# A decoder layer with a state-space scan: one scan plan over all chunks, fronts and out projections planned beside it

**Trace summary.** How to read it: one execution, slowest core, us unless ns; L and a number is a source line. 1 busy time by engine, 2 the same in 40 slices (tenths; PEclk the granted TensorE clock), 3 DMA queues, 4 the chain that set the end, 5 groups by cost and what they waited for, 6 DMA issues and landing times. The chain is left out here.

```text
span 4050.3 us, 34403 instructions
## 1 busy us (share of the span) xinstructions
PE 3397.8 (84%) x9150; PEld 1615.2 (40%) x9150; DVE 2702.0 (67%) x3343; ACT 2097.9 (52%) x4806; POOL 2484.2 (61%) x1101
## 2 busy tenths in 40 slices
PE   7667898697959898998868899899867889999968
PEld 3223433342424345543334344454324335454444
DVE  4785688668775988257884888447884787642253
ACT  5543644565465557455566557464456657532232
POOL 2886499649972998137991898317993597620000
PEclk9889999798979998999989999899888989999978
DMA  4433344334433553234432444224442343312100
GB/s 171 136 121 103 126 162 160 104 124 153 152 117 97 166 160 119 78 100 153 158 133 70 160 157 133 89 91 141 151 148 76 126 148 115 127 64 81 60 0 21
DMA packets 220828, 481.24 MB, mean 119 GB/s; under 512 B 31836, under 2 KB 32220, under 8 KB 220380
## 3 DMA queue, kind: packets, MB, share of 16 engines
q1 hardware_dynamic: 220636, 479.04, 36.0%
HBM read 468.98 MB, written 9.96 MB: 118 GB/s over the span
## 5 line engine op out<-in xcount | busy, mean ns | idle before, releaser
L1114 POOL TENSOR_TENSOR hb<-hb,bc 128x1024 f32<-128x1024 f32 x512 | 1227.0, 2399 | 110.8 <-issue 54.2
L1104 POOL TENSOR_TENSOR hb<-dtu,bc 128x1024 f32<-128x1024 f32 x481 | 1136.2, 2363 | 169.9 <-PE ps L1828 69.9
L1168 ACT ACTIVATE ps<-dt,a_neg 128x512 f32<-128x512 f32 x1024 | 695.2, 691 | 770.2 <-DVE hb L1483 767.7
L1724 PE MATMUL ps<-fT,wden 128*128 128x512 f32 x2304 | 1034.3, 602 | 45.0 <-DVE res L1554 13.1
L1724 PEld LDWEIGHTS ps<-fT,wden 128*128 128x128 f32 x2304 | 439.5, 193 | 612.1 <-issue 605.1
L1483 DVE TENSOR_TENSOR_SCAN hb<-ps,state,hb 128x512 f32<-128x512 f32 x512 | 626.7, 1266 | 23.5 <-POOL hb L1104 12.9
L1483 DVE TENSOR_TENSOR_SCAN hb<-ps,hb 128x512 f32<-128x512 f32 x512 | 593.8, 1204 | 20.1 <-POOL hb L1104 15.6
L1811 PE MATMUL ps<-wden,hm 128*128 128x512 f32 x1024 | 486.9, 625 | 92.2 <-DVE res L1554 57.1
L1724 PE MATMUL ps<-xnT,wmix 128*128 128x512 f32 x1024 | 472.4, 612 | 93.1 <-DVE se L1596 53.4
L1828 PE MATMUL ps<-hb,ident 128*128 128x512 f32 x608 | 347.2, 682 | 115.8 <-POOL hb L1114 115.6
L1129 POOL TENSOR_TENSOR dtu<-dt,u 128x1024 f32<-128x1024 f32 x32 | 75.5, 2360 | 536.3 <-issue 465.2
(11 more groups left out here) (259 smaller groups left out, 4057.8 us busy)
## 6 DMA issues: line engine op xcount, KB each, us to landing
bc<-bc_dram SPq DMA_DIRECT2D x1024, 256.0 KB, 3.6
wden<-in_w SPq DMA_DIRECT2D x192, 512.0 KB, 3.6
wmix<-in_w_mix SPq DMA_DIRECT2D x96, 512.0 KB, 3.5
watt<-in_w_qof SPq DMA_DIRECT2D x26, 512.0 KB, 4.4
xm<-in_x SPq DMA_DIRECT2D x8, 1024.0 KB, 5.4
res<-in_x SPq DMA_DIRECT2D x8, 1024.0 KB, 7.0
wden<-in_w_qof SPq DMA_DIRECT2D x16, 512.0 KB, 3.5
out<-res SPq DMA_DIRECT2D x8, 1024.0 KB, 4.3
```

Source lines behind the costliest of these rows:

```text
L1104: TTn(hb[:, k % 4], dtu[:, :, :], bc[:, 0, k % 3].unsqueeze(1).broadcast_to([P, 2, CH]), ALU.mult).then_inc(s.s1_ready, 1)
L1114: TTn(hb[:, k % 4], hb[:, k % 4], bc[:, 1, k % 3].unsqueeze(1).broadcast_to([P, 2, CH]), ALU.mult).then_inc(s.s3_done, 1)
L1168: A_(dst, dt[:, p % 2, jj], ACT.Exp, scale=a_neg[:, j, n:n + 1]).then_inc(full_of(key), 1)
L1724: ins = M(dst, a, b, start=start and n == 0, stop=stop and n == len(pairs) - 1)
```

**Starting point.**

| | before |
|---|---|
| time, median of 3 runs | 4051.16 us (4042.74 to 4054.78) |
| span of the profiled execution | 4050.3 us |
| PE busy | 3397.8 us (84%) |
| DVE (VectorE) busy | 2702.0 us (67%) |
| POOL (GpSimd) busy | 2484.2 us (61%) |
| ACT (ScalarE) busy | 2097.9 us (52%) |
| DMA | 481.24 MB, mean 119 GB/s |

**Reference program.**

```python
def _mamba(x, ...):                      # x: rms-normed input
    xz = x @ in_proj_w.T                 # 512 -> 2 * 1024
    u, z = jnp.split(xz, 2, axis=-1)
    u_act = silu(causal_conv4(u) + conv_b)
    dt_r, Bm, Cm = jnp.split(u_act @ x_proj_w.T, [32, 48], axis=-1)   # 16 states
    dt = softplus(dt_r @ dt_proj_w.T + dt_proj_b)
    dA = exp(dt[..., None] * -exp(A_log))            # per channel, per state
    dBu = dt[..., None] * Bm[..., None, :] * u_act[..., None]
    h_t = dA_t * h_{t-1} + dBu_t                     # the scan over time
    y = sum_n(h_n * C_n) + u_act * D
    return (y * silu(z)) @ out_proj_w.T
h = x + _mamba(rmsnorm(x)); h = h + (silu(hn @ w1.T) * (hn @ w2.T)) @ w3.T, hn = rmsnorm(h)
x = layernorm(x + h)
x = layernorm(x + cross_attention(x, ctx))   # 16 heads, 64 keys, learned temperature per head,
                                             # from statistics over a whole sequence
x = layernorm(x + ffn(x))                    # base product plus top-2 of 8 low-rank experts
```

**Patch.** Stream `m` becomes the scan alone: 512 steps of 8 chunks in one list, with the preparing multiply of the next pair (`du`), the sums and the gates. Fronts and out projections become a new stream `f` in small units: the fronts of chunks 0 and 1, then for each c the out projection of c in two halves (`ou`, each half reading all four weight blocks) and the front of c+2. All of `f`, as well as the dt, takes its banks from the shared banks 4 to 7; banks 0 to 3 belong to the scan until it ends. All sums over states are one VectorE add of 1024 elements; `dve_first`, which gave every second multiply by B of chunk 0 to VectorE, and the identity matmuls are gone. `xnT`, `u` and `proj` have two copies; a new tile `stage` holds the input and the convolution's scratch, and the convolution accumulates in its PSUM bank. The state buffers `hb` are 3 for 4, the broadcast rows in use of `bc` 2 for 3, and the multiply by B runs 1 step ahead for 2. The two transposes scale first on ScalarE and then transpose, in place of a matmul with a scaled diagonal. DMA issues follow one list sorted by planned times. The compiler's scratch for dynamic DMA is set to 64.

```diff
+HB, AHEAD, BC = 3, 1, 2
 def front(c):
-    got = [("turn_in", c)] + [("conv", c, i) for i in range(JB + 2)]
-    got += [("proj", c), ("dt", c, 0), ("dt", c, 1), ("sp1", c, 0), ("sp1", c, 1), ("sp2", c, 0), ("sp3", c, 0),
-            ("sp2", c, 1), ("sp3", c, 1), ("sp4", c, 0), ("sp4", c, 1), ("du", c, 0)]
+    got = [("norm", c), ("xs", c)] + [("tin", c, n) for n in range(KC)]
+    for i in range(JB + 2):
+        got += [("cv", c, i)] if i < JB else []
+        got += [("cvu", c, i - 2)] if i >= 2 else []
+        got += [("cva", c, i)] if i < JB else []
+    return got + [("proj", c)]
+
+def f_plan():
+    got = front(0) + front(1)
+    for c in range(CHUNKS):
+        for h in range(2):
+            got += [("ou", c, h, q) for q in range(PAIRS)] + [("out", c, 2 * h), ("out", c, 2 * h + 1)]
+        got += [("rms", c), ("hs", c)] + [("to", c, n) for n in range(KC)]
+        got += front(c + 2) if c + 2 < CHUNKS else []
     return got
...
 def m_plan():
-    got = [("norm", 0)] + front(0)
-    for c in range(CHUNKS):
-        got += scan(c) + end_and_front(c)
-    return got + [("bo", CHUNKS - 1)]
+    got, last = [("du", 0, 0)], CHUNKS * STEPS - 1
+    for g in range(last + 1):
+        got.append(("step", *step_of(g)))
+        if g % NS == NS - AHEAD - 1 and g < last - NS:
+            got.append(("du", *pair_of(g // NS + 1)))
+        if g:
+            got.append(("sum", *step_of(g - 1)))
+        if g and g % NS == 0:
+            got.append(("gate", *pair_of(g // NS - 1)))
+    return got + [("sum", *step_of(last)), ("gate", CHUNKS - 1, PAIRS - 1)]
...
-RING_F, DENSE_BANKS = (0, 1, 2, 3), (4, 5, 6, 7)
-WORK = {"w": 176.0, "x": 176.0, "s": 103.0, "y": 304.0}
+SCAN_BANKS, DENSE_BANKS = (0, 1, 2, 3), (4, 5, 6, 7)
+WORK = {"x": 1534.0, "w": 127.4, "s": 422.9, "y": 661.5, "f": 650.3}
...
-YSLOTS, MSLOTS = 3, 3
+YSLOTS, FSLOTS = 3, 2
...
-        xm = sb("xm", [P, TT, DM])
-        xnT = sb("xnT", [P, KC, CH])
-        u = sb("u", [P, JB, CH])
+        stage = sb("stage", [P, 2056])
+        xnT = sb("xnT", [P, 2, KC, CH])
+        u = sb("u", [P, 2, JB, CH])
         dt = sb("dt", [P, 2, 2, CH])
         dtu = sb("dtu", [P, 2, CH])
-        hb = sb("hb", [P, 4, 2, CH])
-        bc = sb("bc", [P, 2, 3, CH])
+        hb = sb("hb", [P, HB, 2, CH])
+        bc = sb("bc", [P, 2, BC, CH])
...
-                elif kind == "sum" and c:
+                elif kind == "sum":
                     n = c * STEPS + i
                     dve.wait_ge(s.s3_done, n + 1)
...
-                    if both:
-                        V.tensor_tensor(ps[:, 2:4], ps[:, 2:4], hb[:, i % 4], ALU.add).then_inc(s.sum_done, 1)
-                    else:
-                        V.tensor_tensor(ps[:, 2], ps[:, 2], hb[:, i % 4, 0], ALU.add).then_inc(s.sum_done, 1)
+                    V.tensor_tensor(ps[:, 2:4], ps[:, 2:4], hb[:, n % HB], ALU.add).then_inc(s.sum_done, 1)
...
-                elif kind == "sum":
-                    p, n = divmod(i, NS)
-                    if dve_sums(c, p):
-                        continue
-                    for jj in (1,) if c else (0, 1):
...
-                        ins = M(dst, ident[:, :], hb[:, i % 4, jj], start=False, stop=n == NS - 1)
```

More of the change, by code:

```diff
@@ L49, in dve_first @@
[L49 to L78, removed]
@@ L96, in l_plan, with sp_plan @@
+def sp_plan(c, j):
+    return [("dt", c, j), ("sp1", c, j), ("sp2", c, j), ("sp3", c, j), ("sp4", c, j)]
+def l_plan():
+    got = sp_plan(0, 0) + sp_plan(0, 1)
+    for n in range(CHUNKS * PAIRS):
+        c, p = pair_of(n)
+        for j in (2 * p, 2 * p + 1):
+            got += [("z", c, j), ("zt", c, j), ("zg", c, j)]
+        if n + 1 < CHUNKS * PAIRS:
+            c, p = pair_of(n + 1)
+            got += sp_plan(c, 2 * p) + sp_plan(c, 2 * p + 1)
     return got
@@ L112, in y_plan @@
         got += swiglu(c) + [("var", c, t) for t in range(TT)] + [("rstd", c)] + [("scale", c, t) for t in range(TT)]
-        got += [("turn", c, c4) for c4 in range(KC)] + [("query", c, c4) for c4 in range(KC)]
+        got += [("turn", c, c4) for c4 in range(KC)] + [("query", c, c4) for c4 in range(KC)] + [("bo", c, t) for t in range(TT)]
     return got
@@ L257, in parts, with part @@
     b, last, got = c // 2, TT - 1, []
-    def part(eng, us, *after, takes=(), gives=(), late=0.0):
-        got.append((eng, us, after, None, late, takes, gives))
+    def part(eng, us, *after, takes=(), gives=(), name=None):
+        got.append((eng, us, after, name, takes, gives))
     def mine():
         return (u, len(got) - 1)
-    if kind == "key":
+    if kind == "norm":
+        part(ACT_, 5.2, ("x_load", c), ("hs", c - 2))
+        part(DVE, 0.2, mine())
+    elif kind == "xs":
+        part(ACT_, 3.2, ("norm", c))
+    elif kind == "tin":
+        part(PE, 0.65, ("xs", c), takes=(("xt", c, i),))
+        part(ACT_, EV, mine(), ("z", c - 2, JB - 1), gives=(("xt", c, i),))
+    elif kind == "cv":
+        part(PE, 4 * MM, ("tin", c, KC - 1), ("f_load", F_FIRST.get(u)), takes=(("u", c, i),))
+    elif kind == "cva":
+        part(ACT_, 1.6, ("cv", c, i), ("tin", c, KC - 1), ("cva", c, i - 2))
+        part(DVE, 2.24, mine())
+    elif kind == "cvu":
+        part(ACT_, EV, ("cva", c, i))
+        part(DVE, 0.68, mine(), gives=(("u", c, i),))
+    elif kind == "proj":
+        part(PE, 8 * MM, ("cvu", c, JB - 1), ("f_load", F_FIRST.get(u)), takes=(("x", c),))
+        part(ACT_, EV, mine(), ("dt", c - 2, JB - 1), gives=(("x", c),))
+    elif kind == "du":
+        part(POOL, 2.35, ("sp4", c, 2 * i), ("sp4", c, 2 * i + 1), ("s1", *step_of((c * PAIRS + i) * NS - 1)))
+    elif kind == "step":
+        g, total = c * STEPS + i, CHUNKS * STEPS
+        for n in range(AHEAD + 1) if g == 0 else (g + AHEAD,) if g + AHEAD < total else ():
+            at = step_of(n)
+            part(POOL, 2.35, ("du", *pair_of(n // NS)), ("sum", *step_of(n - HB)), ("bc_load", at[0]), name=("s1", *at))
+        for n in (0, 1) if g == 0 else (g + 1,) if g + 1 < total else ():
+            at = step_of(n)
+            for jj in range(2):
+                part(ACT_, 0.68, ("scan", *step_of(n - 1), jj), ("sp4", at[0], 2 * (at[1] // NS) + 1), name=("exp", *at, jj))
+        if c % 2 == 0:
+            part(ACT_, 0.2, ("scan", c, i, 1), name=("saved", c, i))
+        if i % NS == 0:
+            part(ACT_, 1.4, ("gate", *pair_of(g // NS - 1)), name=("yp", c, i // NS))
+        for jj in range(2):
+            part(DVE, 1.25, ("s1", c, i), ("exp", c, i, jj), name=("scan", c, i, jj))
+        part(POOL, 2.35, ("scan", c, i, 1), ("saved", c, i), name=("s3", c, i))
+    elif kind == "sum":
+        part(DVE, 1.3, ("s3", c, i), ("yp", c, i // NS))
+    elif kind == "gate":
+        part(DVE, 1.5, ("zg", c, 2 * i + 1), ("sum", c, NS * i + NS - 1))
+    elif kind == "ou":
+        part(PE, 4 * MM, ("gate", c, PAIRS - 1), ("res_load", c), ("f_load", F_FIRST.get(u)),
+             takes=(("out", c, 2 * i), ("out", c, 2 * i + 1)) if u[3] == 0 else ())
+    elif kind == "out":
+        part(DVE, EV, ("ou", c, i // 2, PAIRS - 1), ("res_load", c), gives=(u,))
+        part(ACT_, 0.9, mine())
+        part(POOL, 1.3, mine())
+    elif kind == "rms":
+        part(ACT_, 1.6, *(("out", c, n) for n in range(TT)))
+        part(DVE, 0.2, mine())
+    elif kind == "hs":
+        part(ACT_, 3.2, ("rms", c))
+    elif kind == "to":
+        part(PE, 0.65, ("hs", c), ("query", c - 1, KC - 1), takes=(("ft", c, i),))
+        part(ACT_, EV, mine(), gives=(("ft", c, i),))
+    elif kind == "key":
@@ L299, in parts @@
     elif kind == "w3a":
-        part(DVE, EV, ("w3", *key), gives=(("w3", *key),))
+        part(DVE, EV, ("w3", *key), ("out", c, u[3]), gives=(("w3", *key),))
     elif kind == "var":
@@ L367, in parts @@
     elif kind == "woa":
-        part(DVE, EV, ("wo", *key), ("bo", c), gives=(("wo", *key),))
+        part(DVE, EV, ("wo", *key), ("bo", *key), gives=(("wo", *key),))
+    elif kind == "bo":
+        part(POOL, 1.3, ("turn", c, KC - 1))
     elif kind in ("lg", "hh"):
@@ L420, with f_weights @@
 YW_FIRST, YW_SRC, YW_RELEASE = y_weights()
-YSLOTS, MSLOTS = 3, 3
-W_X, W_Z, W_O, W_END = 4, 5, 9, 13
+YSLOTS, FSLOTS = 3, 2
+W_Z, W_O = 4, 8
+def f_weights():
+    first, src, release = {}, [], []
+    for u in f_plan():
+        kind, c = u[0], u[1]
+        if kind == "cv" and u[2] % 2 == 0:
+            first[u] = len(src)
+            src.append(u[2] // 2)
+            release.append((("u", c, u[2] + 1), ("cv", c, u[2] + 1)))
+        elif kind == "proj":
+            first[u] = len(src)
+            src.append(None)
+            release.append((("x", c), u))
+        elif kind == "ou":
+            first[u] = len(src)
+            src.append(W_O + u[3])
+            release.append((u, u))
+    return first, src, release
+F_FIRST, F_SRC, F_RELEASE = f_weights()
 def loaded_after():
@@ L432, in loaded_after @@
             got[("load", u)] = YW_RELEASE[n - YSLOTS][1]
+    for u, n in F_FIRST.items():
+        if n >= FSLOTS:
```

(114 more changed lines are left out.)

560 lines of the change are left out of this document (218 added, 342 removed), and 5 rows, old and new, of the table PHASE.

**Predicted.** The prediction took the kernel as bound by turns: GpSimd's steps and pauses before, VectorE, closely followed by TensorE, after. Chunk 0's 390 us plus 2790 us end the scan at 3180; plus 490 and 10, about 3680 us, range 3450 to 3930.

**Effect.** Faster: a run takes 9.3% less time than it did.

| | before | after |
|---|---|---|
| time, median | 4052.97 us (4042.74 to 4057.54, 4 runs) | 3670.09 us (3667.46 to 3680.54, 4 runs) |
| ratio after / before | | 0.9067, 95% interval 0.9048 to 0.9086 |
| span of the profiled execution | 4050.3 us | 3668.2 us |
| PE busy | 3397.8 us | 3004.8 us |
| DVE busy | 2702.0 us | 2788.1 us |

The kernel takes 9.3% less time. The page of the changed kernel has these rows for the engines and the scan; they answer to the earlier trace rows. L1080 is now the multiply by C, L1070 that by B, L1435 the sum over states. In these rows `POOL` is GpSimd, `DVE` VectorE, `ACT` ScalarE and `PE` TensorE.

What follows compares the result with a forecast made beforehand.

Steps and rivals of the forecast that it cites:

- GpSimd sets the pace in a scan, the pauses are its waits for the front and for the out projection: Inside chunks, GpSimd's two multiplies, 2399 and 2363 ns, pace each step; between chunks it waits some 112 us at seven boundaries.
- The amounts moved: Whole kernel: TensorE falls from 3397.8 to 3030 us; VectorE gains 172 us for sums, less some 40 for returned multiplies.
- VectorE comes later than TensorE and sets the scan's end, 2400 us at 0.83 to 0.88: Scan after chunk 0: VectorE's other 2400 us of work, at 0.83 to 0.88 busy, need 2790 us, ending at 3180 us.
- TensorE gives nearly the same, 2740 us behind 390 us: From 390 us to the scan end: TensorE's 2465 us of work at 0.90 busy need some 2740 us.
- Chunk 0 until 390 us: Kernel start: chunk 0 takes until 390 us, with 300 us of VectorE work, as no dense work exists yet.
- The tail, 490 us and 10 more: After the last step: 490 us as before, plus 10 us for dense work left over.
- The way to the other side, four shared banks and shallower buffers at 7.1 us a step: Scan: engines' fixed orders wait for each other, scan ends at 3715 us, kernel at 4205 us; slower had chance 0.14.

**Why the prediction was right, and where its reasoning was not.**

The forecast was 3680 us (3450 to 3930), measured were 3670.09 us. The main cause of the gain is that the scan no longer stops between chunks: the seven stretches from the last step of one chunk to the first of the next shrank from 888 to 37 us. With this undone, each front again behind the previous out projection, the sums left on VectorE and the order planned anew for it, seven stretches of 973 us in all came back and the kernel took 4128 us, with TensorE 339 us less busy than before the change. How much of the 851 us is kept depends on TensorE's load too: with part of SwiGLU's products done twice, 203 us more on TensorE, the kernel took 3866 us, 196 us more than the changed one. With 240 of the 304 matmuls for sums back on TensorE it took 3950 us, though that run also waited 301 us inside chunks in an order planned anew. So the freed TensorE alone brings nothing in time, while the merged scans with most of the sums on TensorE bring some 104 of the 383 us.

- **GpSimd sets the pace in a scan, the pauses are its waits for the front and for the out projection.** Right. The undisturbed step is about 4.6 us in both kernels, two multiplies of 2.36 us, and the pauses went.
- **The amounts moved.** TensorE was put at 3030 us, measured 3004.8. VectorE was put at some 2834 us (172 more, 40 less), measured 2788.1. The sums came out as expected, 624.3 us for 627; the term that was too small was the 40 us for the 31 first multiplies of chunk 0 that went back to GpSimd, which had taken 64.6 us. The remaining 18 us lie in small operations, `sdev<-mv,sdev` for one, 18.3 us before and 8.0 after for the same 22.
- **VectorE comes later than TensorE and sets the scan's end, 2400 us at 0.83 to 0.88.** This is the step that failed. Its number was near (last step at 3180 us, measured 3154), but with VectorE's sums cut from 512 to 8 columns, 501 us off VectorE, the last step came only 8 us earlier. A busy share read from the fullest stretches of the old trace gave a likely length, not a cause. That the forecast came within 10 us is in part luck: this wrong step was 26 us late, and the tail was put 14 us too short.
- **TensorE gives nearly the same, 2740 us behind 390 us.** Its work from 430 to 3156 us was 2397.6 us, for 2465 put there, and its share 0.88, for the 0.90 assumed. This bound is real in one direction: 203 us more on TensorE, in products that no step of the scan waits for, cost 196 us. In the other it is not alone: with a part of the same products left out, 159 us less, the kernel took 50 us less.
- **What the merged order costs was missing from the sum.** The steps grew from 2590 to 3018 us, and were 2635 us again with the fronts put back between the scans. In two stalls that were followed through the trace, units of the front, the out projection and the attention stand ahead of the scan's units in ScalarE's one fixed order. In the one of 20 us at 1218 us the exponentials stood behind the norm of the next front, and that norm 3.71 us behind its input's load; in the other, of 18 us, the saving of the state (a copy of the scan's last column) stood behind 16 exponentials of the attention. GpSimd's waits for that saving grew from 37.8 to 219.1 us, its largest wait in the new scan; no run relieved ScalarE, so for the other stalls the cause is argued and not shown. The excess of the step distances over 6 us is 639 us in the changed kernel, and about the same, 644 and 625 us, with VectorE or TensorE relieved. The Trainium skill says on the page "TensorE: Matmul & The Clock Gate", part "Part 2: What happens when you issue a matmul", that of the engines only TensorE reorders, and it only the weight loads; the trace agrees: VectorE stood idle for 14.22 us ahead of a reciprocal of that norm, and took nothing from behind it.
- **Chunk 0 until 390 us.** Its last step started at 428 us: the first came 15 us later than before, and nine long distances hold another 37 us. VectorE was busy 266 of the 330 us from 100 to 430, TensorE 95.
- **The tail, 490 us and 10 more.** Measured 514.
- **The way to the other side, four shared banks and shallower buffers at 7.1 us a step.** It did not come: a step takes 6.0 us on average (3018 us over 504 distances). For the two broadcast buffers the trace speaks plainly: GpSimd waited 2.1 us for the load of a B row, where it had waited 62.8 us with three. With three state buffers GpSimd waited 107.0 us in all for a sum to free one. Whether a fourth buffer would give these back was not tried.

The Trainium skill's page "Perfetto Trace Analysis", section "Optimization Strategy", says that a kernel whose most contended engine changes over time can gain by interleaving its regimes. The trace agrees: dense work that ran while GpSimd stood, and scans that ran while TensorE had room, now share the time, 0.88 busy on TensorE and 0.81 on GpSimd (2210 of 2726 us), for 0.84 and 0.71 in the kernel before from 84 to 3561 us.

**What to carry to other kernels.**

When two regimes are merged, look at what each engine has left in the merged stretch, not at what it had in either. Here TensorE's load was worth little while the pauses stood (151 us less gave 23 us); once they were gone, 203 us more cost 196 us, and 159 us less gave 50. And a gain that matches a moved load to within 10 us is no proof: undo each part alone.

In a fixed order per engine, a unit of another stream that is at work or waits for a load stops all that stands behind it. After a merge, count the step distances that are longer than the steady pace. If they do not move when an engine's load is cut evenly, look at what stands ahead of the late unit in each of them. Whether another order would remove them was not tried here.

When work is taken off TensorE, look at its granted clock before you count the gain: twice here it was lower with the smaller load (0.887 for 0.921, 0.891 for 0.905), and matmuls that were not touched took longer.

**What the runs showed of the hardware.**

A multiply with both inputs in SBUF on VectorE, beside GpSimd's multiplies of the same kind, was not the 1.2 us that its size suggests. The line's view in the kernel before, with columns count, ns min/median/max, first and last start:

```profile
L1490 DVE TENSOR_TENSOR hb<-dtu,bc x31: 1199/1982/3412, 83.7 to 358.1; 128x1024 f32<-128x1024 f32 x31
```

The add of the same 1024 elements with one operand in PSUM took 1199 to 1233 ns in all its 512 executions of the changed kernel. GpSimd's multiply by C took up to 4270 ns in the kernel before and at most 2400 ns in the changed one, when no such multiply ran on VectorE. The trace of the kernel before shows the two taking turns; these are rows of both engines' timelines by time, with start and duration in us:

```profile
131.40 2.35 POOL L1104 TENSOR_TENSOR hb<-dtu,bc 128x1024 f32<-128x1024 f32 x1 [0.53 <-PE ps L1828]
133.18 1.65 DVE L1490 TENSOR_TENSOR hb<-dtu,bc 128x1024 f32<-128x1024 f32 x1
133.70 3.33 POOL L1114 TENSOR_TENSOR hb<-hb,bc 128x1024 f32<-128x1024 f32 x1
```

VectorE's multiply ends 1.08 us after GpSimd's first one has ended, much as if it had only then begun, and GpSimd's second ends 2.20 us after VectorE's. It is so throughout: of the 31 multiplies on VectorE, 23 began while one of GpSimd's ran and ended 1.08 to 1.09 us after it, and all 25 multiplies by B or C of GpSimd that took over 2600 ns overlap one of the 31. The Trainium skill states on the page "SBUF — State Buffer", in the section "SBUF: two separate sides", that VectorE with two SBUF inputs and GpSimd take one port pair in turn, each for a whole instruction; the trace agrees: each of the two got through only once the other's instruction had ended, up to 3412 ns on VectorE where one alone took 1199 ns. The saving from this is bounded by the rows: GpSimd's mean for the multiply by C fell from 2399 to 2356 ns, 21 us in 512.

A second one: 608 matmul instructions cut from 512 to 16 columns, in a chain that waits for GpSimd, still counted 294 ns each for 682, so their busy time fell from 347.2 to 120.3 us and not to a thirty-second. TensorE as a whole lost 151 us: the mean granted clock was 0.887 for 0.921, and the other matmuls took some 76 us longer.
